# Second layer's logits: source rows of every tenth step picked by products with one-hots

**Profile.** One profiled execution on the slowest core, in us unless ns is written; L12 is line 12 of the kernel. 1 busy time (PEld: TensorE's weight loads), 2 busy tenths in 40 slices (PEclk: granted clock), 3 DMA queues, 4 the chain that ended last, 5 costly groups with the idle time before them and its releaser, 6 DMA issues. The chain is left out here.

```text
span 4884.8 us, 96213 instructions
## 1 busy us (share of the span) xinstructions
PE 3479.6 (71%) x19486; PEld 2286.1 (47%) x19487; DVE 3053.1 (63%) x7800; ACT 1238.0 (25%) x4444; POOL 2858.3 (59%) x3308
## 2 busy tenths in 40 slices
PE   3334323999978599997657765599999986655566
PEld 1333322444437344444546654355555573355555
DVE  8777764666657466666743333787777722366665
ACT  0000002323221122221100000488888710011111
POOL 0677751777747277775567775366666500077773
PEclk9999995888879688888955555799999958877767
DMA  1332222666740255542066666122333316522222
GB/s 25 58 58 55 55 59 73 200 202 203 204 104 1 62 132 130 131 130 37 0 172 181 180 180 143 41 74 74 73 73 73 67 52 287 203 54 52 51 51 33
DMA packets 526488, 492.50 MB, mean 101 GB/s; under 512 B 241193, under 2 KB 415047, under 8 KB 521159
## 3 DMA queue, kind: packets, MB, share of 16 engines
q1 hardware_dynamic: 277430, 296.27, 21.3%
q0 software_dynamic: 84032, 88.67, 10.5%
q10 hardware_dynamic: 164944, 106.67, 7.5%
HBM read 350.30 MB, written 140.94 MB: 101 GB/s over the span
## 5 line engine op out<-in xcount | busy, mean ns | idle before, releaser
L1203 POOL DMA_INDIRECT l3aY<-rows,l3src x440 | 424.9, 966 | 500.6 <-POOLq L819 366.8
L1678 ACT ACTIVATE l1vxs<-l1vxa,l1val 128x64 f32<-128x64 f32 x2640 | 649.0, 396 | 127.4 <-POOL l1vxa L1641 127.4
L2029 POOL DMA_INDIRECT recS_dram<-rbuf,idx x416 | 416.3, 1001 | 277.5 <-DVE idx L2202 167.7
L604 POOL DMA_INDIRECT l0a1R<-table,recS x440 | 422.5, 960 | 216.2 <-issue 128.5
L604 POOL DMA_INDIRECT l0a0R<-table,recS x440 | 425.0, 966 | 209.3 <-issue 130.0
L1426 POOL DMA_INDIRECT l1aR<-rows,l1src x440 | 427.8, 972 | 189.0 <-issue 123.8
L1769 PE MATMUL l1vps_s<-l1vY,l1vH 128*128 128x291 f32 x1760 | 493.5, 422 | 5.5 <-DMA l1vH<-l_onehots 3.2
L1304 PE MATMUL l3aps_s<-l3aY,l3aH 128*128 128x193 f32 x880 | 256.7, 456 | 233.0 <-DVE l3aY L1242 233.0
L2278 PE MATMUL ps_sel<-C,HT 128*128 128x25 f32 x832 | 197.8, 391 | 308.3 <-DVE Cc L2171 308.3
L1769 PEld LDWEIGHTS l1vps_s<-l1vY,l1vH 128*128 128x128 f32 x1760 | 317.0, 190 | 166.3 <-issue 86.1
L1729 DVE TENSOR_TENSOR l1vY<-l1vps_d,l1vxs 128x576 f32<-128x576 f32 x440 | 313.4, 752 | 127.7 <-POOL l1vxs L1643 76.3
(11 more groups left out here) (581 smaller groups left out, 7212.3 us busy)
## 6 DMA issues: line engine op xcount, KB each, us to landing
l2A<-adj SPq DMA_DIRECT2D x39, 1600.0 KB, 14.9
adj<-zeros SPq DMA_DIRECT2D x55, 732.0 KB
l1akk<-keys SPq DMA_DIRECT2D x110, 256.0 KB, 3.0
l_onehots<-l1aH ACTq DMA_DIRECT2D x110, 256.0 KB
l1vH<-l_onehots SPq DMA_DIRECT2D x110, 256.0 KB
row<-in_src_by_tile SPq DMA_DIRECT2D x106, 256.0 KB
l0a0loc<-locS_dram SPq DMA_DIRECT2D x111, 128.0 KB
l0a1loc<-locS_dram SPq DMA_DIRECT2D x111, 128.0 KB
```

What stands on the lines that cost most here:

```text
L604: nc.gpsimd.indirect_dma_start(out=R[y][:, k, :], out_offset=None, in_=c.table, in_offset=bass.IndirectOffsetOnAxis(ap=c.recS[:, g * U + k ...
L1203: nc.gpsimd.indirect_dma_start(out=Y[y][:, k, D:2 * D], out_offset=None, in_=c.rows_flat, in_offset=bass.IndirectOffsetOnAxis(ap=src[:, g ...
L1678: last = A_.activation(view[:, s, :], xa[h][:, k, :], ACT.Copy, scale=val[:, ds(at + k, 1), 1 + s:2 + s].rearrange("p a f -> p (a f)"))
L2029: last = nc.gpsimd.indirect_dma_start(out=c.recS_dram, out_offset=bass.IndirectOffsetOnAxis(ap=idx[h][:, k:k + 1], axis=0), in_=rbuf[h][:, ...
```

**Starting point.**

| | before |
|---|---|
| time, median of 3 runs | 4893.11 us (4854.41 to 4898.76) |
| the profiled execution, its own time | 4886.51 us |
| its span | 4884.8 us |
| PE (TensorE) busy | 3479.6 us (71%) |
| DVE (VectorE) busy | 3053.1 us (63%) |
| ACT (ScalarE) busy | 1238.0 us (25%) |
| POOL (GpSimd) busy | 2858.3 us (59%) |
| first to last gather of the changed stage | 2461.3 to 3022.0 us |
| mean granted clock of TensorE | 0.807 |

**Reference program.**

```python
x_src = node_feat[edge_src]
...
edge_key = f(Wk1, Wk2, Wk3)          # x_src times functions of the edge
q = node_feat[edge_dst]
k0 = edge_key[:, :d]
k1 = edge_key[:, d:].reshape(n_edges, d, s)
scal = jnp.concatenate([q * k0, jnp.einsum('ed,eds,es->ed', q, k1, edge_sh)], axis=-1)
edge_logit = scal @ W_logit
```

**Modification.** Of every five groups, the first and the third (`FAR`) gather three steps instead of four, so 44 of the 440 gathers are gone. The fourth step's source rows are made on the chip. In the preparation the node numbers of those 44 x 128 slots (and of the other groups' fourth steps, stored alike) are turned by TensorE, copied and stored to DRAM. In the stage a broadcast DMA puts 128 such numbers on all partitions (64 KB); VectorE compares them with the node numbers of each of the 25 blocks, 25 instructions of 128 elements that write bf16; TensorE multiplies the 25 one-hots with the blocks' rows, all three parts side by side (192 columns), and adds up in PSUM; VectorE adds the three parts and writes the 64 numbers into the gathered group's buffer. The three pieces of work for one step are spread over the groups ahead. The loops of SyncE and TensorE are unrolled by five, as the others' were. The diff, cut to its core:

```diff
         c.val_dram = nc.dram_tensor("val_dram", (P, STEPS * 9), F32, kind="Internal").ap()
         c.recS_dram = nc.dram_tensor("recS_dram", (P * STEPS, 4), I32, kind="Internal").ap()
+        c.src_rows = nc.dram_tensor("src_rows", ((GROUPS + U) * P,), F32, kind="Internal").ap()
         c.adj = nc.dram_tensor("adj", (P * ITERS * CLEAR, 1), F32, kind="Internal").ap()
...
@@ -1320,6 +1321,7 @@
 
 
 HEADS = 4
+FAR = (0, 2)
...
@@ -1413,16 +1415,24 @@
         s_loc = [sem(f"{name}loc{h}") for h in range(RING)]; s_kk = [sem(f"{name}kk{h}") for h in range(RING)]
         s_ht = sem(name + "ht"); s_q = sem(name + "q"); s_z = sem(name + "z"); s_t = sem(name + "t")
         s_sc = sem(name + "sc"); s_l = sem(name + "l"); s_L = sem(name + "L")
+        node = sb(name + "node", [P, BLOCKS], F32, st)
+        far_src = [sb(f"{name}far_src{r}", [P, P], F32, st) for r in range(2)]
+        far_hot = [sb(f"{name}far_hot{r}", [P, BLOCKS, P], BF16, st) for r in range(2)]
+        ps_f = [pb(f"{name}ps_f{r}", [P, BANK], st)[:, 0:3 * D] for r in range(2)]
+        s_node = sem(name + "node"); s_fs = [sem(f"{name}far_src{r}") for r in range(2)]
+        s_fh = sem(name + "far_hot"); s_far = sem(name + "far"); s_got = sem(name + "far_got")
         block = st.enter_context(nc.Block(name))
 
         @block.gpsimd
         def _(pool):
+            nc.gpsimd.iota(node[:], pattern=[[P, BLOCKS]], base=0, channel_multiplier=1,
+                           allow_small_or_imprecise_dtypes=True).then_inc(s_node, 1)
             for g in range(GROUPS):
                 y = g % DEEP
                 if g >= DEEP:
                     pool.wait_ge(s_z, g - DEEP + 1)
                     pool.wait_ge(s_G[y], (g // DEEP) * 16)
-                for k in range(U):
+                for k in range(U - (y in FAR)):
                     nc.gpsimd.indirect_dma_start(
                         out=R[y][:, k, :], out_offset=None, in_=c.rows_flat,
                         in_offset=bass.IndirectOffsetOnAxis(ap=src[:, g * U + k:g * U + k + 1], axis=0)).then_inc(s_g[y], 16)
...
@@ -1439,6 +1449,17 @@
 
             g = m * RING + h
             return g % DEEP, j * RING + (g // DEEP + 1)
+
+        def rows_landed(eng, y, uses):
+
+            eng.wait_ge(s_g[y], uses * (16 * (U - (y in FAR))))
+            if y in FAR:
+                eng.wait_ge(s_got, uses * 2 - (1 if y == FAR[0] else 0))
+
+        def ahead(j, m, h, plan):
+
+            at = plan.get(m * RING + h)
+            return None if at is None else j * 4 + at
 
         @block.sync
...
@@ -1452,14 +1473,29 @@
                 apart(sp, c.s_apart)
                 sp.dma_start(kk[h][:], c.keys[:, ds(g * W, W)]).then_inc(s_kk[h], 16)
 
+            def far_sources(f, g, r):
+                if not isinstance(f, int) or f >= 2:
+                    sp.wait_ge(s_fh, f - 1)
+                    apart(sp, c.s_apart)
+                sp.dma_start(far_src[r][:], c.src_rows[ds(g * P, P)].partition_broadcast(P)).then_inc(s_fs[r], 16)
+
+            def iteration(i, j, m):
+                g = i * RING
+                for h in range(RING):
+                    f = ahead(j, m, h, {0: 2, 2: 3, 5: 4, 7: 5})
+                    if f is not None:
+                        far_sources(f, j * 10 + {0: 5, 2: 7, 5: 10, 7: 12}[m * RING + h], {0: 0, 2: 1, 5: 0, 7: 1}[m * RING + h])
+                    node_rows(g + h + 1, (h + 1) % RING)
+                    key_rows(g + h, h)
+
+            far_sources(0, 0, 0)
+            far_sources(1, 2, 1)
             node_rows(0, 0)
-            with sp.Fori(0, ITERS) as i:
-                g = i * RING
-                node_rows(g + 1, 1)
-                key_rows(g, 0)
-                node_rows(g + 2, 0)
-                key_rows(g + 1, 1)
+            iteration(0, 0, 0)
+            loop(sp, iteration)
             sp.wait_ge(s_loc[0], 16 * (ITERS + 1))
+            for r in range(2):
+                sp.wait_ge(s_fs[r], 16 * 23)
 
         @block.scalar
...
-                dve.wait_ge(s_g[y], uses * (16 * U))
+                rows_landed(dve, y, uses)
...
 
+            def far_onehot(f, loads, r):
+                dve.wait_ge(s_fs[r], loads * 16)
+                if not isinstance(f, int) or f >= 2:
+                    dve.wait_ge(s_far, f - 1)
+                for b in range(BLOCKS):
+                    last = V.tensor_scalar(far_hot[r][:, b, :], far_src[r][:], node[:, b:b + 1], None, ALU.is_equal)
+                last.then_inc(s_fh, 1)
+
+            def far_rows(f, y, uses, g, r):
+                dve.wait_ge(s_far, f + 1)
+                if not isinstance(g, int) or g >= DEEP:
+                    dve.wait_ge(s_z, g - DEEP + 1)
+                    dve.wait_ge(s_G[y], (uses - 1) * 16)
+                V.tensor_reduce(R[y][:, U - 1, :], ps_f[r].rearrange("p (j d) -> p d j", j=3), AX.X, ALU.add
+                                ).then_inc(s_got, 1)
+
+            def far_onehot_at(j, m, h):
+                o = m * RING + h
+                f = ahead(j, m, h, {2: 2, 4: 3, 7: 4, 9: 5})
+                if f is not None:
+                    far_onehot(f, j * 2 + {2: 2, 4: 2, 7: 3, 9: 3}[o], {2: 0, 4: 1, 7: 0, 9: 1}[o])
+
+            def far_rows_at(j, m, h):
+                o = m * RING + h
+                f = ahead(j, m, h, {1: 1, 4: 2, 6: 3, 9: 4})
+                if f is not None:
+                    y, uses = {1: (2, 1), 4: (0, 2), 6: (2, 2), 9: (0, 3)}[o]
+                    far_rows(f, y, j * RING + uses, j * 10 + o + 1, {1: 1, 4: 0, 6: 1, 9: 0}[o])
+
             dve.sem_inc(s_ht, RING)
...
                 onehot(0, h)
+            far_rows(0, 0, 1, 0, 0)
             product(0, 0, 0, 0, False)
             turned_onehot(0, 2)
             product(1, 0, 0, 1, False)
             scal(0, 0, 0)
+            far_rows_at(0, 0, 1)
 
             def iteration(i, j, m):
                 g = i * RING
@@ -1548,11 +1618,15 @@
                 product(g, j, m, 0, True)
                 scal(g - 1, i - 1, 1)
                 onehot(i, 0)
+                far_rows_at(j, m, 0)
+                far_onehot_at(j, m, 0)
                 dve.wait_ge(s_q, g + 1)
                 turned_onehot(0, i + 2)
                 product(g + 1, j, m, 1, True)
                 scal(g, i, 0)
                 onehot(i, 1)
+                far_rows_at(j, m, 1)
+                far_onehot_at(j, m, 1)
 
             loop(dve, iteration)
             scal(GROUPS - 1, ITERS - 1, 1)
...
@@ -1588,18 +1662,39 @@
 
             pe.sem_inc(s_l, RING)
             pe.sem_inc(s_L, RING)
+            def far(f, r):
+                pe.wait_ge(s_fh, f + 1)
+                if not isinstance(f, int) or f >= 2:
+                    pe.wait_ge(s_got, f - 1)
+                for b in range(BLOCKS):
+                    last = T.matmul(ps_f[r], far_hot[r][:, b, :], x[:, b, :, :].rearrange("p j d -> p (j d)"),
+                                    start=(b == 0), stop=(b == BLOCKS - 1))
+                last.then_inc(s_far, 1)
+
+            def far_at(j, m, h):
+                f = ahead(j, m, h, {0: 1, 3: 2, 5: 3, 8: 4})
+                if f is not None:
+                    far(f, {0: 1, 3: 0, 5: 1, 8: 0}[m * RING + h])
+
             dst_rows(0, 0, blocks_at(nc, PE, c.blkD, 0), False)
+            far(0, 0)
+            far_at(0, 0, 0)
             dst_rows(1, 1, blocks_at(nc, PE, c.blkD, 1), False)
             turn(0, 0)
-            with pe.Fori(1, ITERS) as i:
+
+            def iteration(i, j, m):
                 g = i * RING
                 both = blocks_at(nc, PE, c.blkD, g, RING)
                 dst_rows(g, 0, both[0:U], True)
                 turn(g - 1, 1)
                 project(g - 2, 0)
+                far_at(j, m, 0)
                 dst_rows(g + 1, 1, both[U:], True)
                 turn(g, 0)
                 project(g - 1, 1)
+                far_at(j, m, 1)
+
+            loop(pe, iteration)
             turn(GROUPS - 1, 1)
             project(GROUPS - 2, 0)
...
         ps_loc = [pb(f"ps_loc{o}", [Q, W], st) for o in range(2)]
+        srcF = sb("k_srcF", [P, GROUPS], F32, st)
+        srcT = sb("k_srcT", [Q, P], F32, st)
+        ps_src = pb("ps_src", [Q, P], st)
+        s_srcF = sem("k_srcF")
         s_loc = sem("k_loc"); s_lt = sem("k_loc_turned"); s_ltc = sem("k_loc_copied")
         s_out = sem("k_out"); s_srcc = sem("k_srcs"); s_rs = sem("k_records"); s_v = sem("k_v"); s_key = sem("k_key"); s_t = sem("k_turned")
         s_c = sem("k_copied"); s_prev = sem("k_prev"); s_pen = sem("k_pen"); s_nxt = sem("k_next")
...
-            sp.wait_ge(s_out, 96)
+            sp.dma_start(c.src_rows[GROUPS * P:].rearrange("(a f) -> a f", a=1), c.zeros[0:1, :]).then_inc(s_out, 16)
+            sp.wait_ge(s_ltc, 3)
+            sp.dma_start(c.src_rows[0:GROUPS * P].rearrange("(q f) -> q f", q=Q), srcT[:]).then_inc(s_out, 16)
+            sp.wait_ge(s_out, 128)
 
         @block.scalar
         def _(act):
             for o in range(2):
                 act.wait_ge(s_lt, o + 1)
```

(12 more changed lines are left out.)

**Forecast.** GpSimd's gathers were taken to bound the second layer's logits stage. Dropping 44 saves 55 us, 40 kept for a close second path, less 5 for stores and start: 35 us faster, 4858 us, range 4820 to 4930.

**Outcome.** Change in run time: +0.67%.

The changed kernel takes 4920.92 us (median of 20 executions) where the kernel before takes 4893.01 us (20 executions): a ratio of 1.0067, 95% interval 1.0048 to 1.0086. It is slower, by 28 us in the medians. The forecast was 35 us faster.

What follows compares the result with a forecast made beforehand.

Steps and rivals of the forecast that it cites:

- What bounded the stage: Second layer's logits stage: GpSimd sets the pace, 440 gathers at 1.25 us each, some 562 us in all.
- The sizes of the added work: Logits stage, per pick: compares 3 to 5 us on VectorE, products 4.3 us on TensorE, reduction 0.35 us.
- The clock: Logits stage: dense product runs lift TensorE's clock from 0.50 to its upper level part-time, bringing TensorE under 500 us.
- the forecast's main rival: Logits stage: clock stays 0.50, TensorE paces with 606 instead of 562 us, total 4942 us; over 1% slower: 0.26.
- that still fits under 507 us: Logits stage: VectorE's added 150 to 235 us beside its own 219 us fit in under 507 us.
- the 55 us: Logits stage: dropping 44 gathers at 1.25 us takes 55 us off GpSimd's path, if nothing else takes over.
- Start and end: Preparation's stores and the logits stage's start: 5 us subtracted from the gain.
- The second path: Logits stage: VectorE's 60.9 us wait for one-hots' numbers shows a path close behind, so 40 of 55 us kept.

**Why the forecast was wrong.**

The main cause of the slowdown: the 25 compares of a pick (one step's 128 source rows, made on the chip) on VectorE (5.1 us) and its 25 products on TensorE (4 us) took turns instead of overlapping, since each stands in an in-order queue ahead of what the other engine needs next. The added work ran one after the other with the old and became the pace. With the compares merely moved one group earlier, and no instruction less, the stage fell from 599.0 to 546.3 us (580.3 us in the kernel before), and the kernel took 4858.62 us against 4887.06 us of the kernel before. The measured 4920.92 us does lie inside the stated range of 4820 to 4930 us, but on the other side of the time before: that the range holds it is no merit of the forecast's mechanism.

- **What bounded the stage: right.** The forecast had GpSimd's gathers, at 1.25 us each, set the pace of the kernel before. With the 44 gathers left out and nothing put in their place the stage took 530.9 us instead of 580.3 us, and the kernel 4841.59 us against 4887.06 us. The forecast had 55 us for this, it measured 49.4 us in the stage.
- **The sizes of the added work: right, one just over its range.** 3 to 5 us were forecast for the compares of a pick, 236.0 / 46 = 5.1 us were measured, just over the upper end, or 0.205 us per compare of 128 elements. For the products of a pick 4.3 us were forecast; 179.7 / 45 = 4.0 us. The reduction was forecast at 0.35 us and took 0.352 us. The Trainium skill (VectorE: DVE Perf Modes, section "The TRN2 errata — SBUF-src ops pay a fixed extra latency per instruction") says that many small tiles pay a fixed latency each and advises at least 512 elements. The trace agrees: at the 0.53 ns per f32 element that the forecast read from two long operations, 128 elements are only 0.07 of the 0.205 us (an estimate), and the old compare of 512 elements took 0.347 us in the same stage, 0.09 us per 128 elements, though with bf16 numbers and not f32.
- **The clock: right.** TensorE was to be lifted from 0.50 part of the time; its granted clock was 0.69 in a middle stretch. With 1 product of 25 it was 0.50 again, with 1 compare of 25 and all products 0.69. So the forecast's main rival, TensorE at 1.2 GHz as the pace with 606 us of work and a time of 4942 us, didn't come: it was busy 73% of that stretch. The kernel got slower in another way, which the forecast didn't list.
- **The step that failed: "that still fits under 507 us".** The forecast let the stage shrink by the dropped gathers to 507 us, since the added work fitted in. It took each engine's busy time alone, 219 + 150 to 235 us on VectorE and under 500 us on TensorE, as if the engines ran side by side. VectorE was indeed busy only 75% of the stage (427.65 us of the 570 us from 2480 us on). But VectorE then waited 110.2 us for TensorE's destination rows, which stood behind the products, and TensorE 146.7 us for the compares. Taking away either side frees the stage: 524.2 us with 1 compare of 25, 559.5 us with 1 product of 25 (there TensorE's clock was 0.50, which may have cost part of the gain; no run parts the two). Letting them overlap does it too, 546.3 us. The Trainium skill (TensorE: Matmul & The Clock Gate, section "Architectural detail: the array is 16× 32×32, not 1× 128×128") says that VectorE's queue is strictly first in, first out, and that TensorE's can pull weight loads ahead of running products. The trace agrees: in the timeline of the changed kernel the destination rows come behind the products, though their one-hots were ready 3.7 us before.
- **What became of the 55 us: nothing was left.** With the picks made and all 440 gathers issued as well, the stage took 598.7 us, where the changed kernel with 396 gathers took 599.0 us.
- **Start and end: too small.** The forecast gave 5 us for the preparation's stores and the start of the stage, and nothing for its end. VectorE makes two blocks of compares (10.24 us) before its first product, which comes 19.0 us after the first gather instead of 8.1 us; by the tenth group 4.4 us of this are left. The end took 6.6 us longer: the schedule prepares two picks for groups that don't exist. Without these two the stage was 7.4 us shorter.
- **The second path: close, but not the limit.** The forecast held back 15 of the 55 us for VectorE's wait for the numbers of the destinations' one-hots. With 44 gathers left out and nothing else added this wait grew from 60.9 to 195.1 us, and the gathers still kept their rate of 78 in 100 us.

What stays open: the medians differ by 28 us, the stage by 18.7 us. The first gather came 3.6 us later, but in other kernels with the same preparation it came from 5.2 us earlier to 1.6 us later than in the changed one. In the one execution of each kernel that was traced, the stage of the values, whose instructions are the same, took 824.0 us instead of 815.3 us. In the traces of the other kernels it took 817.1, 817.4, 818.7, 820.9, 822.3 and 829.2 us. The 8.7 us lie within this spread, so whether they belong to the change or to the execution isn't settled.

**What to carry to other kernels.**

Before adding work to two idle engines, write down the order of one period on both in-order queues and look for what each new block stands in front of: a block of 5 us that the other engine waits for, followed by one of 4 us that the first waits for, costs both, however idle the two look on average. Software pipelining by one more stage (the compares made one group earlier) cost only a few changed lines here and gave back 53 us of the stage. Prefetching schedules should also stop at the last item; what is made for items behind the end stands in the tail.

**What was not expected of the hardware.**

TensorE's added work came with a higher clock: with all the products and 1 compare of 25 the stage was 6.7 us shorter than with neither (524.2 and 530.9 us), at a granted clock of 0.69 instead of 0.50. That the clock made the difference is likely, but no run parts it from the rest.

The two bunches of times, about 4847 to 4864 and 4883 to 4908 us for the kernel before, go back to TensorE's clock in another stage: the transposes of the second layer's output run at either level, whatever the kernel. In both traced executions of the upper bunch (the kernel before and the one with the compares earlier) these transposes take 0.42 us each, in all six of the lower bunch 0.27 us. The two stretches, first of the kernel before and then of the kernel after (columns as in rows 2):

```profile
3918.00:4006.00 88.00, 84.59 (x363) 76.19 (x363) 25.00 (x53) 18.05 (x49) 0.00 (x0) 0.54 0.01 2
```

```profile
3950.00:4003.00 53.00, 49.58 (x366) 44.35 (x364) 24.31 (x52) 18.30 (x50) 0.00 (x0) 0.97 0.02 4
```

The same work takes 88 us at 0.54 and 53 us at 0.97. The kernel with the compares one group earlier also had the low clock there in its traced execution (0.53 in a stretch of 89 us), the one with fewer gathers the high one (0.97, 53 us). What decides between the levels no run here shows.
